# Edge attention of a graph network on one core: the weighing of the value rows split between VectorE and ScalarE

## The reference, cut to the part that is changed

100,000 edges, sorted by destination, attend over 6,250 nodes with 8 heads of 32 numbers, all in float32. The product of the exponentials and the gathered rows of v, summed over the edges of a node, is what the change touches; the division by s is done later, per node.

## Time and profile before

| | |
|---|---|
| time, median of 3 | 3057.21 us (3054.44 to 3064.65) |
| profiled execution, its time and span | 3057.48 us, 3055.7 us |
| TensorE, busy in the whole span | 2356.7 us (77%) |
| VectorE, busy in the whole span | 2027.0 us (66%) |
| ScalarE, busy in the whole span | 610.9 us (20%) |
| GpSimd, busy in the whole span | 1219.9 us (40%) |
| VectorE, 250 to 1780 us | 1472.39 of 1530 us |
| VectorE, 1860 us to the end | 354.71 of 1196 us |

### The profile page before, as it was taken

The page is one execution under the profiler, slowest core; times in us unless marked ns, Lnnn a source line. Parts: engine busy times, 40 slices in busy tenths (PEclk is TensorE's granted clock), DMA queues, the critical chain, the costliest instruction groups (busy, mean ns, idle before and its releaser), DMA issues. The chain is left out here.

```text
span 3055.7 us, 40189 instructions
## 1 busy us (share of the span) xinstructions
PE 2356.7 (77%) x10888; PEld 1913.6 (63%) x10889; DVE 2027.0 (66%) x3644; ACT 610.9 (20%) x1433; POOL 1219.9 (40%) x1113
## 2 busy tenths in 40 slices
PE   0098887777777777777778877999999800799997
PEld 0065666666666666666666665678888800688886
DVE  4355999999999999999999997433333330222221
ACT  0321111111111111111111111333333322233332
POOL 0000756556555555655655650000000047244444
PEclk9599889999999989999988997899999555899998
DMA  3922756666666656656656652100000612244443
GB/s 112 227 94 103 229 170 177 173 174 174 173 174 175 173 171 175 176 167 178 177 170 172 176 166 71 55 27 21 17 17 21 212 64 103 54 69 72 69 69 55
DMA packets 249163, 385.83 MB, mean 126 GB/s; under 512 B 41607, under 2 KB 179464, under 8 KB 248906
## 3 DMA queue, kind: packets, MB, share of 16 engines
q0 software_dynamic: 91552, 259.90, 32.0%
q1 hardware_dynamic: 143114, 109.65, 12.0%
q10 hardware_dynamic: 14368, 14.74, 2.1%
HBM read 320.47 MB, written 63.71 MB: 126 GB/s over the span
## 5 line engine op out<-in xcount | busy, mean ns | idle before, releaser
L576 POOL DMA_INDIRECT kv_rows<-kv_table,src x880 | 926.5, 1053 | 822.8 <-PE sum_ps L835 396.1
L835 PE MATMUL sum_ps<-kv_rows,onehot 128*128 128x264 f32 x1760 | 526.0, 426 | 332.7 <-DVE r L682 332.7
L835 PEld LDWEIGHTS sum_ps<-kv_rows,onehot 128*128 128x128 f32 x1760 | 346.0, 206 | 438.2 <-issue 381.2
L795 PE MATMUL q_ps<-r,onehotT 128*128 x1760 | 501.7, 412 | 0.6 <-issue 0.2
L795 PEld LDWEIGHTS q_ps<-r,onehotT 128*128 128x128 f32 x1760 | 343.1, 206 | 61.1 <-issue 13.8
L743 ACT COPY onehotT<-turn_ps 128x512 f32<-128x512 f32 x220 | 128.7, 585 | 1005.8 <-PE turn_ps L778 1005.8
L1463 POOL DMA_INDIRECT out<-res_m,x_m x112 | 190.7, 1703 | 258.0 <-DVE res_m L1488 233.2
L611 DVE TENSOR_TENSOR kv_rows<-kv_rows,q_ps 128x512 f32<-128x512 f32 x440 | 280.3, 679 | 0.0
L604 DVE TENSOR_TENSOR kv_rows<-kv_rows,ep_ps 128x1024 f32<-128x1024 f32 x220 | 266.4, 1211 | 9.8 <-DMA kv_rows<-kv_table,src 9.8
L673 DVE TENSOR_TENSOR kv_rows<-kv_rows 128x1024 f32<-128x1024 f32 x220 | 267.1, 1214 | 6.2 <-ACT kv_rows L759 5.3
L617 DVE TENSOR_REDUCE raw_scores<-kv_rows 128x32 f32<-128x1024 f32 x220 | 266.9, 1213 | 0.2
(11 more groups left out here) (235 smaller groups left out, 2972.7 us busy)
## 6 DMA issues: line engine op xcount, KB each, us to landing
ef<-in_ef_d SPq DMA_DIRECT2D x440, 64.0 KB
slots_table<-zeros ACTq DMA_DIRECT2D x2, 7196.0 KB, 52.6
x_m<-slots_table SPq DMA_DIRECT2D x56, 257.0 KB, 2.7
kv_rows<-kv_table,src POOLq DMA_INDIRECT x880, 3.9
kv_table<-kv SPq DMA_DIRECT2D x50, 256.0 KB, 2.0
pens<-pens_scratch SPq DMA_DIRECT2D x55, 192.0 KB
expert_w<-in_E SPq DMA_DIRECT2D x2, 4096.0 KB, 21.2
out<-r SPq DMA_DIRECT2D x1, 6528.0 KB, 23.3
```

What stands on the lines that cost most here:

```text
L576: nc.gpsimd.indirect_dma_start(out=kv[:, n % RING, s, 0:2 * D], out_offset=None, in_=a.kv_d, in_offset=bass.IndirectOffsetOnAxis(ap=g.src[ ...
L795: last = nc.tensor.matmul(q_ps[h % Q_BANKS][:, s * D:(s + 1) * D], onehotT[:, n % 2, 2 * half + s, :], g.q[:, bass.ds(win, 1), :].rearrang ...
L835: last = nc.tensor.matmul(sum_ps[step % 2][:, 0:ACC], onehot[:, m % RING, 2 * k + j, :], kv[:, m % RING, 2 * k + j, D:ROW], start=(j == 0) ...
```

```diff
+HALF = UNIT // 2
...
             def weigh(n):
-                rows = kv[:, n % RING, :, D:2 * D].rearrange("p s (h d) -> p s h d", d=DH)
-                ex = kv[:, n % RING, :, 2 * D:ROW][:, :, :, None]
+                rows = kv[:, n % RING, 0:HALF, D:2 * D].rearrange("p s (h d) -> p s h d", d=DH)
+                ex = kv[:, n % RING, 0:HALF, 2 * D:ROW][:, :, :, None]
                 dve.wait_ge(ex_in, n + 1)
-                nc.vector.tensor_tensor(rows, rows, bcast(ex, [P, UNIT, HEADS, DH]), ALU.mult).then_inc(weighed, 1)
+                nc.vector.tensor_tensor(rows, rows, bcast(ex, [P, HALF, HEADS, DH]), ALU.mult).then_inc(weighed, 1)
...
+            def weigh_heads(n):
+                act.wait_ge(ex_in, n + 1)
+                act.wait_ge(kv_in[n % RING], 16 * UNIT * (n // RING + 1))
+                for s in range(HALF, UNIT):
+                    for h in range(HEADS):
+                        part = kv[:, n % RING, s, D + h * DH:D + (h + 1) * DH]
+                        last = nc.scalar.activation(part, part, ACT.Copy, scale=kv[:, n % RING, s, 2 * D + h:2 * D + h + 1])
+                last.then_inc(heads_weighed, 1)
...
-            for n in range(UNITS + 2):
+            for n in range(UNITS + WEIGH_LAG):
...
                 if n % 4 == 1 and 5 <= n <= UNITS + 1:
                     place(n // 4 - 1)
+                if 0 <= n - WEIGH_LAG < UNITS:
+                    weigh_heads(n - WEIGH_LAG)
...
             def sum_pair(m, k):
                 step = 2 * m + k
-                if k == 0:
-                    pe.wait_ge(weighed, m + 1)
+                pe.wait_ge(heads_weighed if k else weighed, m + 1)
```

More of the change, by code:

```diff
@@ L529, in edge_phase @@
         topped, expd, ex_back, ex_in = t.sem("ed_topped"), t.sem("ed_expd"), t.sem("ed_ex_back"), t.sem("ed_ex_in")
+        heads_weighed = t.sem("ed_heads_weighed")
         weighed, summed, accd = t.sem("ed_weighed"), t.sem("ed_summed"), t.sem("ed_accd")
```

## The result

The kernel after the change takes 2933.44 us (median of 4, 2929.96 to 2942.02) against 3055.82 us before (median of 4 on the same chips): 122.4 us less, a ratio of 0.9605 with a 95% interval from 0.9567 to 0.9643. The profiled execution took 2929.96 us, with a span of 2928.2 us.

A forecast was written before the change was run, and what follows sets the result against it. VectorE was taken to bound the edge phase, busy for 1472.39 of 1530 us. Saving 533 ns a unit, 117 us over 220 units, less a few us at most given back, led to 2942 us, range 2922 to 2985 us.

The forecast's parts named there:

- VectorE's saving: Edge phase: a 1215 ns weighing becomes one of 682 ns, saving 533 ns a unit, 117 us over 220 units.
- TensorE's slack: Edge phase: TensorE follows VectorE, with about 1.6 us a unit to give; this was expected to shrink.
- ScalarE's bursts: Per unit, 16 copies of 128x32 on ScalarE: 2 to 3.3 us beside about 0.8 us it has now.
- the new unit: Edge phase after the change: a unit of about 6.5 us, against about 7.0 us before.
- The prediction's rival: ScalarE: activations cost 0.4 us or more each, unit 7.2 us, time about 3100 us; slower by over 0.3%: chance 0.06.
- The size of a burst: ScalarE, each unit: 2 to 3.3 us for 16 copies, from 204 ns alone and 0.45 us for four.
- A few us at most to be given back: Edge phase: a few us at most of the 117 us saved were expected to be lost again.
- The chain at a group's end: Group's end: ScalarE idled 5.17 us before the exponentials, ready over 1 us before VectorE's weighing; bursts should not delay it.

## Why the prediction was right

**The main cause.** VectorE bounds the edge phase, and it now does half of the weighing. From the first to the last sum its busy time fell from 1510.47 to 1393.03 us, and that stretch from 1542.50 to 1427.20 us: 117.4 us of work gone, 115.3 us of time gone. The program went from 3055.82 to 2933.44 us, ratio 0.9605 (0.9567 to 0.9643).

**VectorE's saving was sized right.** The prediction took 1215 ns for the whole weighing and, from another instruction of that size, 682 ns for the half, so 117 us over 220 units. The half takes 684 ns. That VectorE keeps its idle time (32.0 and 34.2 us in the phase) is why nearly all of it arrived. TensorE's slack shrank, as expected: its sums waited for VectorE for 1.6 us a unit before and 1.2 us after. Its granted clock in the phase was 0.92 before and 0.94 after; since TensorE waits for VectorE, and the time gained is what VectorE's busy time lost, the clock is not taken for a cause, though no run held it fixed.

**ScalarE's bursts are hidden.** The prediction said that they fit into the new unit. With ScalarE's half simply left out the kernel took 2933.94 us, no less. With the same 16 activations added to the kernel before, 769.5 us of them, the edge phase took 1542.3 us beside 1542.5, and the program 3055.18 us beside 3053.79. When the activations were doubled, to 32 a unit, ScalarE became the bound, busy 388.79 of 400 us, and the time 3165.05 us. That is the way in which the prediction could have failed; it begins somewhere between 16 activations a unit, which keep ScalarE busy for 253.5 of 400 us, and 32. The prediction's rival wanted 0.4 us or more for each activation; 0.21 us was measured.

**The size of a burst was off.** The prediction gave 2 to 3.3 us, from copies of 128x32 that take 204 ns alone and 0.45 us for four in a row. The burst takes 3.50 us by its listed length, and about 3.4 us up to what follows it. Each activation lasts 314 ns, and (3.50 - 0.314) / 15 gives 212 ns from one start to the next. Within the phase the excess cost nothing, since ScalarE idled 97.6 of 400 us before its copies all the same. The Trainium skill, in "ScalarE: Activation LUTs", section "What ACT_TABLE_LOAD costs", gives an activation 186 ns plus 0.833 ns an element, about 93 ns more for each operand that is one number for each partition, and an overlap of about 93 ns back to back. An estimate from that page for 32 elements is 306 ns alone and 213 ns apart; the trace agrees, with 314 and 212.

**"A few us at most to be given back"** held: about 5 us. With ScalarE's half left out the stretch of the sums was 1422.4 us, 4.8 us shorter than with the change. They lie at the end of the phase, where VectorE has no new units left: there the sums wait 5.0 us for ScalarE's bursts, 4.6 us of it in the last four units.

**The chain at a group's end** was expected to be untouched, as ScalarE had idled 5.17 us before the exponentials of the scores. In the group whose rows are shown it still idles 3.19 us before them. One other step, the exponential of the growth factor, does start 1.5 us late behind a burst (`grown` done at 1018.54, start at 1020.04), and nothing waits for it: TensorE's matmul that reads it starts at 1024.05.

**Not the finer wait.** The change also gives each pair of tiles a wait of its own. With that alone, both halves on VectorE, the kernel took 3073.56 us, 20 us more than before, about what the additional instruction costs VectorE.

**The median lies 8.6 us below the 2942 us predicted.** The forecast is 117 us saved and about 2 us given back, from 3057 us. The phase gave 115.3 us. Of the 8.6 us, 1.4 us is the kernel before itself, whose median was 3057.21 us when the forecast was made and 3055.82 us with one more execution. The other 7 us is luck in the forecast's terms: the unchanged stretch behind the phase varies by more, 1172.9 us in the profile before and 1157.4 to 1167.4 us in five others.

## What to carry to other kernels

Where one in-order engine is busy for 98% of a stretch, as VectorE here, what is taken off it arrives almost whole, and the receiving engine may do the work less efficiently (here 739 us of ScalarE's busy time for 117 us of VectorE's) as long as its own unit stays shorter than the bound. Read the receiving engine's time from start to start and not from durations, and look at its place in the program order: what it must do in time for others has to fall outside the burst. At the end of the phase, where the bounding engine runs dry, the slower engine shows.

## What the runs showed of the hardware that was not expected

**Consecutive VectorE instructions overlap by about 0.08 us where neither waits for the other.** A weighing listed with 1.22 us is followed by the next instruction 1.13 us after its start, and one with 0.68 us after 0.60 us. Where the next one waits for the result, nothing overlaps: in the kernel before, `shifted_sc` starts at 1019.08, 0.03 us after the end of `top`, which it reads (1018.69, 0.36 us long). Exchanging one instruction for a shorter one is sized rightly by the difference of durations (0.53 us either way); adding one is not. Splitting the weighing in two on VectorE was expected to cost 34 us by durations, and cost 20 us; from start to start it is 220 x 0.08 = 18 us, an estimate (VectorE's busy time rose by 14.5 us, its idle time by 5.3).

**GpSimd's gathers got shorter, though the change doesn't touch them.** Groups over the whole span, first of the kernel before, then of the kernel after:

```profile
L576 POOL DMA_INDIRECT kv_rows<-kv_table,src x880 | 926.5, 1053 | 822.8 <-PE sum_ps L835 396.1 <-issue 219.4 <-POOLq L297 207.4
```

```profile
L578 POOL DMA_INDIRECT kv_rows<-kv_table,src x880 | 850.8, 967 | 787.0 <-PE sum_ps L849 359.3 <-issue 219.7 <-POOLq L297 208.0
```

The mean fell from 1053 to 967 ns. Timeline of the kernel before, with VectorE's weighing (L673) and its addition to k (L604):

```profile
1001.53 1.21 DVE L604 TENSOR_TENSOR kv_rows<-kv_rows,ep_ps 128x1024 f32<-128x1024 f32 x1
1001.60 0.94 POOL L576 DMA_INDIRECT kv_rows<-kv_table,src  x1 [0.30 <-issue]
...
1015.06 1.20 DVE L673 TENSOR_TENSOR kv_rows<-kv_rows 128x1024 f32<-128x1024 f32 x1
...
1015.57 1.52 POOL L576 DMA_INDIRECT kv_rows<-kv_table,src  x1 [0.30 <-issue]
```

A gather usually takes 0.94 us, also when it begins inside the addition, one of whose inputs lies in PSUM. The one that began 0.51 us into the weighing took 1.52 us: longer by 0.58 us, about the 0.69 us that the weighing still had to go. VectorE's own time did not grow (1.20 us). It is no single case: of the kernel before, 158 gathers listed singly between 350 and 1780 us begin inside a weighing, and they took 1.02 to 1.93 us, each about 0.82 us more than the weighing still had to go; those that begin inside the addition to k, the multiplication by q, the reduction or the addition to the accumulators took 0.94 to 0.96 us. A shorter weighing holds gathers up less. The mean followed the weighing in every run: 967 ns with ScalarE's half left out and 956 ns with the activations doubled, 1052 ns with the activations added to the kernel before and 1050 ns with two halves on VectorE. That the shorter gathers brought time is not shown, and there is little room for it: VectorE's addition to k waited 9.8 us for gathered rows in the whole span before, and 10.6 us after. The Trainium skill, in "SBUF — State Buffer", section "SBUF: two separate sides", has VectorE and GpSimd take turns on a shared pair of ports that a VectorE instruction with two inputs in SBUF holds against a GpSimd operation that reads SBUF; the rows agree with that direction, as both inputs of the weighing lie in SBUF and the gather reads its indices from there. The other direction, a weighing held up by a gather that began first, does not show: the 91 weighings of the same stretch that begin inside a gather took 1.20 to 1.25 us.
